# The order of columns in the content's matmuls: from stepped reads of q to stepped addresses in PSUM

## What was changed

Both forms compute the same products and put them in the same places of the bank. Before, a matmul read its 256 columns of `q2` in the order x/2, x%2, y, with steps of two elements along y, and wrote them in runs of 32 neighbouring float32 words (a half of y). After, it reads the 256 elements as they lie (x/2, y, x%2), and the address of the result alternates between two values of x, 64 words apart. Both lie in one bank, `(a x g y)`.

```diff
 def content(k, context):
     for j in range(2):
-        both = bank[:, banks[j], :].rearrange("p (a x g y) -> p g a x y", x=XB, g=2, y=HALF)
+
+        both = bank[:, banks[j], :].rearrange("p (a x g y) -> p g a y x", x=XB, g=2, y=HALF)
         for g in range(2):
             for h in range(2):
                 mm = pe.matmul(both[h * 64:h * 64 + 64, g], context[:, hp % 2, h, :],
-                               q2[:, hp % 2, h, g, 4 * (i + j):4 * (i + j) + 4, :, :]
-                               .rearrange("p a y x -> p a x y"),
+                               q2[:, hp % 2, h, g, 4 * (i + j):4 * (i + j) + 4, :, :],
                                start=(g == 0 and k == 0), stop=False, skip_group_check=True)
     return mm
```

## The program it belongs to

```python
qkv = jnp.einsum('bcxy,oc->boxy', gn(x), w_qkv)          # q, k, v: (b*8, 64, m), m = x*y = 4096
k = jax.nn.softmax(k, axis=-1)
context = jnp.einsum('ndm,nem->nde', k, v)
content_out = jnp.einsum('nde,ndm->nem', context, q)     # <- the change
Sx = jnp.einsum('ndxy,xid->nixy', q4, Px)
Yh = batchnorm(jnp.einsum('nixy,neiy->nexy', Sx, v4))
Sy = jnp.einsum('ndxy,yid->nixy', q4, Py)
rel_pos_out = jnp.einsum('nixy,nexi->nexy', Sy, Yh)
out = content_out + rel_pos_out
return x + jnp.einsum('bcxy,oc->boxy', out, w_out) + b_out
```

## The kernel as it stood

| | |
|---|---|
| median of 3 runs | 2912.08 us (2909.36 to 2917.21) |
| the profiled execution | 2908.83 us, its span 2907.0 us |
| busy over the span | PE 89%, PEld 72%, DVE 69%, ACT 58%, POOL 48% |
| mean granted TensorE clock | 0.956 |

### Profiler output for the unedited kernel

How to read it: one execution, slowest core, us unless ns; L and a number is a source line. 1 busy time by engine, 2 the same in 40 slices (tenths; PEclk the granted TensorE clock), 3 DMA queues, 4 the chain that set the end, 5 groups by cost and what they waited for, 6 DMA issues and landing times. The chain is left out here.

```text
span 2907.0 us, 119666 instructions
## 1 busy us (share of the span) xinstructions
PE 2596.9 (89%) x54900; PEld 2105.4 (72%) x54900; DVE 2017.8 (69%) x3126; ACT 1689.4 (58%) x2984; POOL 1402.7 (48%) x617
## 2 busy tenths in 40 slices
PE   4899999899899999999999996689899898989897
PEld 3787787787687787787777785667676767666674
DVE  7577677677667667667667655787677768677774
ACT  3655655655555565565565564566565656566563
POOL 0424424424434344334344343776766767676761
PEclk9999999999999999999999998799999999999999
DMA  2423523522532542532544335577768777777763
GB/s 99 128 72 82 156 62 88 144 68 75 141 83 68 132 99 69 141 90 68 127 104 119 94 87 121 133 196 194 186 179 229 177 207 172 214 194 197 187 172 109
DMA packets 448615, 382.35 MB, mean 132 GB/s; under 512 B 307312, under 2 KB 374128, under 8 KB 448112
## 3 DMA queue, kind: packets, MB, share of 16 engines
q1 hardware_dynamic: 429680, 341.14, 46.7%
q10 hardware_dynamic: 18432, 33.56, 3.2%
HBM read 205.79 MB, written 168.82 MB: 129 GB/s over the span
## 5 line engine op out<-in xcount | busy, mean ns | idle before, releaser
L843 POOL TENSOR_TENSOR k_f<-k_f,negmax 128x1024 f32<-128x1024 f32 x128 | 303.3, 2397 | 858.7 <-DVE negmax L810 858.7
L456 PE MATMUL bank<-w_hi,x_hi 128*128 128x256 f16 x2048 | 572.0, 279 | 11.0 <-DVE x_lo L735 7.7
L456 PE MATMUL bank<-w_hi,x_lo 128*128 128x256 f16 x2048 | 565.4, 276 | 3.8 <-issue 3.8
L456 PE MATMUL bank<-w_lo,x_hi 128*128 128x256 f16 x2048 | 566.2, 276 | 0.0
L1290 POOL TENSOR_TENSOR x_f<-x_f,ones 128x1024 f32<-128x1024 f32 x127 | 287.2, 2261 | 227.7 <-DMA x_f<-y_scratch 223.2
L1242 DVE TENSOR_TENSOR yb_lo<-x_f,yb_hi 64x1024 f16<-64x1024 f32 x192 | 367.5, 1914 | 31.8 <-ACT yb_hi L1156 28.8
L750 DVE TENSOR_TENSOR v_lo<-bank,v_hi 128x256 f16<-128x256 f32 x512 | 214.0, 421 | 249.5 <-ACT v_hi L598 246.7
L597 ACT ACTIVATE k_f<-bank 128x256 f32<-128x256 f32 x512 | 200.5, 392 | 289.1 <-PE bank L456 287.6
L456 PEld LDWEIGHTS bank<-w_hi,x_hi 128*128 128x128 f16 x2048 | 297.0, 145 | 22.5 <-issue 15.0
L456 PEld LDWEIGHTS bank<-w_lo,x_hi 128*128 128x128 f16 x2048 | 299.7, 146 | 2.3
L456 PEld LDWEIGHTS bank<-w_hi,x_lo 128*128 128x128 f16 x2048 | 297.5, 145 | 2.6
(11 more groups left out here) (152 smaller groups left out, 8312.7 us busy)
## 6 DMA issues: line engine op xcount, KB each, us to landing
y_scratch<-yst SPq DMA_DIRECT2D x256, 256.0 KB, 4.7
x_f<-y_scratch SPq DMA_DIRECT2D x256, 256.0 KB, 6.3
q<-q_scratch SPq DMA_DIRECT2D x256, 256.0 KB, 4.9
x_f<-x SPq DMA_DIRECT2D x64, 512.0 KB, 5.8
q_scratch<-q_hi SPq DMA_DIRECT2D x128, 256.0 KB
q_scratch<-q_lo SPq DMA_DIRECT2D x128, 256.0 KB
x_res<-x SPq DMA_DIRECT2D x128, 256.0 KB, 6.1
out<-x_res ACTq DMA_DIRECT2D x128, 256.0 KB, 4.2
```

The source lines that it names most:

```text
L456: mm = pe.matmul(outs, lhs[a], rhs[m], start=first and n == 0, stop=last and n == 2, **kw)
L843: pool.tensor_tensor(kk, kk, negmax[:, :].unsqueeze(1).to_broadcast([P, 8, P]), ALU.add).then_inc(shifted, 1)
```

## Timing with the edit

Change in run time: +1.3%.

The change makes the kernel slower: 2954.76 us (2947.41 to 2956.72, 4 runs) against 2913.89 us before, a ratio of 1.013 with a 95% interval of 1.011 to 1.015. The profiled execution took 2955.08 us, its span 2953.3 us. The content's matmul stands on line 1114 now.

The account below looks back on a forecast made before the run. TensorE, busy 958.24 of 1074 us, was taken to bound the stretch. The content's 90 us on the chain nearly doubling adds 80 to 90 us, reading in order gives back next to nothing: 2994 us, range 2905 to 3025 us.

Parts of the forecast that it names:

- the time of two columns for each: Content matmuls' results in the bank: each scattered column takes the time of two, some 1.7 to 1.8 us for sixteen.
- What reading in order gives back: Content matmuls' reads: sixteen could fall from 0.91 to 0.86 us at best, 6 us over the kernel.
- the part that is exposed: Second pass: the content's 90 us on the chain of waits nearly double, plus 80 to 90 us.
- the content's share of the chain of waits: Second pass: the content matmul's line stands on the chain with 8.4%, which is 90 us.
- the rest: Second pass: added content time beyond the plus 80 to 90 us, absorbed by TensorE's waits for VectorE.

## Review

### Why the forecast had the direction right and the size wrong

The forecast was slower, 2994 us, some 80 us more than before, in a range of 2905 to 3025 us. The kernel took 2954.76 us against 2913.89 before: slower by 41 us, half of that.

**The main cause of the measured outcome** is the address order of the results in PSUM. With each of a matmul's 256 columns on its own, 64 words from the one before, two matmuls side by side take 0.21 us in place of 0.12, and the sixteen matmuls of a content 1.73 us in place of 0.91. With the changed kernel's reads kept and the results put on neighbouring words, the kernel took 2914.39 us against 2917.07 for the kernel before, and eight matmuls 0.46 us. With the old reads kept and the results two words apart, eight took 0.85 us and the kernel 2952.67 us. The forecast said that no row priced such writes, and reckoned with the time of two columns for each, 1.7 to 1.8 us for sixteen: that was right, on an assumption that no row stood behind.

With the results in runs of two words that begin on an even word, eight matmuls take 0.46 us, as with runs of 64, and with single words 0.84 to 0.85 us. The runs of two jumped by 128 words at every second column and cost nothing that the timeline shows. These paces are what was measured; no row or run shows how the bank comes to them.

**What reading in order gives back** was put at 6 us at best, and that was right in size: eight matmuls that read in order and write neighbours start the next eight after 0.46 us, against 0.48 as the median with steps, so 0.02 us twice for each of 128 contents, about 6 us of TensorE time at most. The kernel's time with reads and writes both in a row, 2914.39 against 2917.07 us, shows no clear difference (ratio 1.0004, 0.9982 to 1.0025). In the changed kernel none of it appears: with single words eight matmuls take 0.84 us with the reads in order and 0.85 with steps.

**The step that failed** is the part that is exposed. The forecast held that TensorE, busy for 958.24 of 1074 us, bounds the whole second pass. It took the content's share of the chain of waits, 8.4% of 1074 us or 90 us, and nearly doubled it, plus 80 to 90 us, and left the rest of the added time, some 20 us, to TensorE's waits. The chain share did grow like that: 14.9% of 1120 us is 167 us, 77 us more. But the second pass grew by 35.1 us only. The pieces of the chain are not added to each other when one grows, where another chain runs nearly as late beside it. The added TensorE time is 105 us; 35 us of it made the pass longer, 47 us came out of TensorE's idle time (122.6 us of the pass before, 76.1 after), and the remaining 23 us are put down to a higher granted clock, which is taken up below. By stretch, where a stretch runs from the first content of one pair of heads to that of the next:

- Where the projection lies beside a pair of heads and TensorE has no idle time at all (39.00 us busy of 39.00), each content costs its full 0.83 us: 42.32 us after. This is the first pair of an image. Seven images pay 3.3 us each there and the first image, where TensorE has 12 us of idle time, 1.6 us: 24.7 of the 35.1 us.
- In the second and third pair of each image, with no projection, the round through ScalarE and VectorE sets the period. TensorE was busy 18.68 of 23.58 us and then 22.13 of 23.60 us: it fills its own waits, and the period stays.
- In the fourth pair TensorE has the projection's work and little idle time: 14.6 us in seven images. Their 28 contents add 23 us; these stretches grow by 5.3 us, the idle time shrinks by 7.6 us, and the remaining 10 us are put down to the clock, whose lower level held for 43.7 us of them before and for 20.3 us after.

The chain of the second pair's stretch before shows it. TensorE's pieces are its first 2.7 us, and then VectorE carries it (start, us, what):

```profile
2266.14 1.04 PE bank L1113 x13
2267.18 1.52 PE bank L1124 x48
2268.72 0.60 ACT o_hi L1182
...
2279.16 2.48 DVE sy_lo L1253 x4
2281.64 0.60 DVE o_lo L1259
2282.24 1.65 DVE yb_lo L1242
```

And after, where the content's piece is longer and the next one shorter by almost as much, as the chain now leaves TensorE for ScalarE after the first bank's 24 matmuls:

```profile
2291.54 1.85 PE bank L1114 x16
2293.39 0.82 PE bank L1124 x24
2294.23 0.60 ACT o_hi L1182
```

So the content is on the chain in both, its piece grows by 0.81 us, and the period is 23.58 and 23.60 us. The forecast spoke of TensorE's waits as absorbing "the rest" beside the 90 us; waits and clock together absorbed more than half of what it had counted as exposed as well.

Two runs test this with the same added TensorE time in each. With the changed form in the second and third pair of every image alone, the kernel took 2921.49 us against 2917.07, ratio 1.0016 (0.9995 to 1.0036). With it in the first and fourth alone, 2946.84 against 2914.40 us, ratio 1.0124 (1.0088 to 1.016), which is about the whole price of the change. The lines to sum by stretch stand in the trace before: 32 contents lie in first pairs, 32 more in fourth pairs with 0.4 to 3.3 us of idle time in each stretch, and 64 in stretches that another engine sets. 32 times 0.82 us is 26 us, plus a part of the next 26 us: 2940 to 2965 us, an estimate made afterwards.

**The clock** gave back a part, and the forecast had no term for it. The granted clock of the second pass rose from 0.94 to 0.97, with TensorE less idle. Of its two levels in these traces, 1.00 and 0.50, the lower one held for 140 us of the pass before, with TensorE busy in 107.3 of them, and for 70 us after, with TensorE busy in 53.6. At the lower level one of the projection's matmuls began 0.43 us after the one before it (0.216 at 1.00), the 48 of a relative part took 2.67 us (1.51), and eight of the content began 0.84 us before the next eight (0.48). Taken at half the pace throughout, the 53.7 us of difference are worth some 27 us of TensorE time; this is an estimate, on the high side where the pace fell by less than half, beside the 23 us that the sum above leaves. In the second and third pairs the periods stayed as they were while the clock rose (in one image from 0.96 to 1.00 with 23.58 and 23.60 us, and from 0.90 to 1.00 with 24.97 and 24.93 us). In the fourth it did count. The end of one fourth-pair stretch before has TensorE idle for 2.67 us, for which the profile shows no releaser, then the lower level (a granted clock of 0.50) from 2352.75 to 2356.15 us (start, us, what):

```profile
2349.50 2.67 issue
2352.17 1.97 PE bank L1124 x43
2354.14 6.25 PE bank L1141 x24
```

After, at the same place, the idle piece is shorter and the clock stays at 1.00:

```profile
2378.35 1.57 issue
2379.92 1.41 PE bank L1124 x43
2381.33 4.96 PE bank L1141 x23
```

The two pieces of work are 1.85 us shorter and the idle one 1.10 us, against 2.44 us more for the three contents behind the stretch's first projection. With the middle pairs changed alone the clock of the pass was 0.96, over 77 us at the lower level, and the pass was 1.8 us shorter than before, with no clear difference in the kernel's time. Whether the middle pairs would have kept their length without the clock's rise is not shown.

### What to carry to other kernels

If reads and writes of a matmul can't both be in a row, keep the results in runs of at least two neighbouring float32 words (the runs of two here began on an even word), and let the operand be read with small steps: steps of two float16 elements cost 0.02 us in 0.48, results without a neighbour nearly double the time (0.84 against 0.46 us). Before a term of the chain of waits is multiplied, cut the stage into its periods and look in each whether the engine of that term idles; what it takes longer counted in full here only in the periods where it was busy throughout. Then look at the granted clock of the other periods: here TensorE's idle time fell from 122.6 to 76.1 us, the clock rose from 0.94 to 0.97, and the rise gave back some of the time, an estimated 23 to 27 us of TensorE's. That the shorter idle time caused the rise is not shown.

### What the runs showed of the hardware

Two things stood in no row of the trace before. The distance between single words made next to no difference for the two that were tried: two words cost as much as 64 (0.85 and 0.84 us for eight matmuls of 256 columns). And runs of two, with a jump of 128 words between every two, are as good as runs of 64: 0.46 us for eight, both with the reads in order. Runs of 32 with the reads in steps took 0.48 us. The first eight matmuls, part of which open the bank, and the second eight, which only add to what is there, slow down alike: the changed kernel's first eight take 0.84 us to the next, and its whole piece of sixteen 1.73 us.
